# One-hot matrices of the early rows: from a compare on VectorE to Squares and a Relu on ScalarE

### What does this kernel compute?

```python
# layer 0
Wxh = x @ Wl.T + bl
h = silu(rbf @ Wf1.T + bf1)
f_ij = h @ Wf2.T + bf2
msg = f_ij * Wxh[dst]
agg = segment_sum(msg, src, num_segments=N)
y = x + agg                       # normalized, gamma, beta
x = layernorm(x + y_normalized)
# layer 1
msg = x[src] * edge_weight[:, None]
agg = segment_sum(msg, dst, num_segments=N)
h = relu((agg + x) @ W1 + b1) @ W2 + b2
x = layernorm(x + h)
```

### Which lines change?

ScalarE's `early_copies` negates the keys of a unit, then writes for each tile the squares of (0 to 127) minus the key, and turns the squares into a one-hot matrix with Relu(1 - square). The compare on VectorE and its call are gone. The matrices lie one tile after the other instead of interleaved, and TensorE reads them so.

```diff
+            minus_key = work[:, work_at + T * P + T * D:work_at + T * P + T * D + EARLY_MOST]
...
                     def early_copies(n):
                         rows = early_rows[n.slot][:, 0:n.tiles * RW // 2]
                         to = bass.ds(n.at, n.tiles)
+                        row_keys = rows.bitcast(BF16).rearrange("p (t w) -> p t w", w=RW)[:, :, 3 * D:3 * D + 2]
                         e.wait_ge(e_ld[n.slot], (n.number // S) * 16 + 16)
-                        e.copy(early_keys[:, :, to],
-                               rows.bitcast(BF16).rearrange("p (t w) -> p t w", w=RW)[:, :, 3 * D:3 * D + 2].rearrange("p t k -> p k t"))
-                        e.copy(early_ew[:, to], rows.rearrange("p (t w) -> p t w", w=RW // 2)[:, :, RW // 2 - 1]).then_inc(e_kc, 1)
+                        e.activation(minus_key[:, 0:n.tiles], row_keys[:, :, 0], ACT.Copy, scale=-1.0).then_inc(e_kc, 1)
+                        e.copy(early_keys[:, :, to], row_keys.rearrange("p t k -> p k t"))
+                        e.copy(early_ew[:, to], rows.rearrange("p (t w) -> p t w", w=RW // 2)[:, :, RW // 2 - 1])
+                        place = early_places[n.slot % 2]
+                        e.wait_ge(e_mm, n.number + S - 1)
+                        e.wait_ge(e_kc, n.number * 2 + 1)
+                        for t in range(n.tiles):
+                            last = e.activation(place[:, t * P:(t + 1) * P], iota[:, 1:P + 1], ACT.Square, bias=minus_key[:, t:t + 1])
+                        last.then_inc(e_kc, 1)
+                        e.wait_ge(e_kc, n.number * 2 + 2)
+                        e.activation(place[:, 0:n.tiles * P], place[:, 0:n.tiles * P], ACT.Relu, scale=-1.0, bias=1.0).then_inc(e_oh, 1)
...
# TensorE, early_sums
-                        place = early_places[n.slot % 2][:, 0:P * n.tiles].rearrange("p (n t) -> p n t", t=n.tiles)
+                        place = early_places[n.slot % 2]
                         for t in range(n.tiles):
                             for c in range(PARTS):
-                                last = e.matmul(early_sum, place[:, :, t], rows[:, t, c * D:(c + 1) * D],
+                                last = e.matmul(early_sum, place[:, t * P:(t + 1) * P], rows[:, t, c * D:(c + 1) * D],
...
# VectorE
-                    def early_onehot(n):
-                        e.wait_ge(e_kc, n.number + 1)
-                        e.wait_ge(e_mm, n.number + S - 1)
-                        place = early_places[n.slot % 2][:, 0:P * n.tiles].rearrange("p (n t) -> p n t", t=n.tiles)
-                        e.tensor_tensor(place, early_keys[:, 0:1, bass.ds(n.at, n.tiles)].broadcast_to([P, P, n.tiles]),
-                                        iota_rep[:, :, 0:n.tiles], ALU.is_equal).then_inc(e_oh, 1)
...
-                        if now and now.exists:
-                            early_onehot(now)
```

More of the change, by code:

```diff
@@ L1236, in early_total, with steady @@
                                         xs[:, at, :].rearrange("p b d -> p (b d)"), ALU.add)
-                    def steady(i, j, now=None, before=None):
+                    def steady(i, j, before=None):
                         if before and before.exists:
@@ L1265, in pass_ @@
                         for j in range(S):
-                            steady(i, j, unit(i, j, k, opening), unit(i, j, k, opening, 2))
+                            steady(i, j, unit(i, j, k, opening, 2))
                     block_onehot(0, 0)
@@ L1274, in _ @@
                     for j in range(S - 1):
-                        steady(passes - 1, j, unit(passes - 1, j, K, False), unit(passes - 1, j, K, False, 2))
+                        steady(passes - 1, j, unit(passes - 1, j, K, False, 2))
                     early_total(unit(passes - 1, S - 1, K, False, 2))
```

### What does the profiler show before the change?

How to read it: one execution, slowest core, us unless ns; L and a number is a source line. 1 busy time by engine, 2 the same in 40 slices (tenths; PEclk the granted TensorE clock), 3 DMA queues, 4 the chain that set the end, 5 groups by cost and what they waited for, 6 DMA issues and landing times. The chain is left out here.

```text
span 3336.3 us, 57622 instructions
## 1 busy us (share of the span) xinstructions
PE 2050.5 (61%) x18002; PEld 1372.5 (41%) x18002; DVE 2552.9 (77%) x4984; ACT 1002.0 (30%) x2288; POOL 2335.2 (70%) x2177
## 2 busy tenths in 40 slices
PE   2465555565555566666666666763783666658776
PEld 2122222222222223333344444443783555547776
DVE  6477777777777777778877787774875999988887
ACT  3122222222222222222222222221676666640001
POOL 0377777777777777777777777774334888868775
PEclk7688888878888878888888888885755677779998
DMA  9833333333333334444444444533664999989997
GB/s 300 218 102 94 94 94 94 94 94 96 96 97 94 95 115 127 127 132 131 138 137 144 137 152 147 151 114 119 196 174 134 354 359 360 357 323 401 392 397 281
DMA packets 261036, 605.79 MB, mean 182 GB/s; under 512 B 112671, under 2 KB 129951, under 8 KB 248199
## 3 DMA queue, kind: packets, MB, share of 16 engines
q1 hardware_dynamic: 167722, 376.15, 36.1%
q0 software_dynamic: 67488, 210.15, 17.0%
q10 hardware_dynamic: 25637, 17.04, 1.9%
HBM read 403.92 MB, written 199.25 MB: 181 GB/s over the span
## 5 line engine op out<-in xcount | busy, mean ns | idle before, releaser
L1307 POOL DMA_INDIRECT region_rows<-x_space,pos x1664 | 1654.0, 994 | 558.2 <-issue 500.7
L1111 PE MATMUL ps_cnt<-ident,work 128*128 128x128 f32 x832 | 177.9, 353 | 755.5 <-DVE work L1211 755.5
L1020 ACT CAST x_space<-ps_cnt 128x512 bf16<-128x512 f32 x208 | 121.9, 586 | 1469.3 <-PE ps_cnt L1111 1451.6
L1111 PEld LDWEIGHTS ps_cnt<-ident,work 128*128 128x128 f32 x832 | 116.8, 177 | 928.0 <-issue 928.0
L1200 DVE TENSOR_REDUCE rank<-work 128x8 f32<-128x784 f32 x208 | 323.4, 1555 | 21.4
L1104 PE MATMUL ps_fx<-work,w_wf 128*128 128x512 f32 x416 | 251.7, 689 | 93.4 <-ACT work L1010 91.8
L1216 DVE TENSOR_TENSOR work<-ps_cnt,x_space 128x512 f32<-128x512 f32 x208 | 143.9, 692 | 143.7 <-ACT x_space L1020 141.9
L1074 PE MATMUL ps_th<-x_space,w_wf 128*128 128x512 f32 x416 | 221.8, 616 | 15.4 <-DMA x_space<-rbf 15.4
L1097 PE MATMUL ps_fx<-work,x_space 128*64 128x512 bf16 x1248 | 225.6, 478 | 0.0
L1196 DVE TENSOR_TENSOR work<-onehot,ps_rank 128x784 f32<-128x784 bf16 x208 | 202.0, 971 | 7.3
L1180 DVE COPY x_space<-edges_space 128x16 f32 (+1 forms) x208 | 40.4, 194 | 214.5 <-DMA region_rows<-x_space,pos 214.3
(11 more groups left out here) (273 smaller groups left out, 5403.5 us busy)
## 6 DMA issues: line engine op xcount, KB each, us to landing
tmp_space<-key_rows SPq DMA_DIRECT2D x98, 576.0 KB
x_space<-rbf SPq DMA_DIRECT2D x104, 512.0 KB
tmp_space<-rel_rows SPq DMA_DIRECT2D x104, 512.0 KB
region_rows<-x_space,pos POOLq DMA_INDIRECT x1664
tmp_space<-region_rows SPq DMA_DIRECT2D x48, 441.0 KB, 4.0
tmp_space<-region_rows SPq DMA_DIRECT2D x25, 588.0 KB, 5.0
tmp_space<-region_rows SPq DMA_DIRECT2D x25, 539.0 KB, 4.5
run_rows<-x_space SPq DMA_DIRECT2D x30, 436.5 KB
```

Of the source, the lines that this page charges most:

```text
L1111: last = e.transpose(ps_cnt[:, t * P:(t + 1) * P], product[:, t * P:(t + 1) * P], ident[:, :])
L1307: e.indirect_dma_start(out=region_rows, out_offset=bass.IndirectOffsetOnAxis(ap=pos[j][:, t:t + 1], axis=0), in_=rows_f[j][:, t, :], in_of ...
```

### How long did it take before?

| | before |
|---|---|
| median time | 3338.47 us |
| the profiled execution, its own time | 3338.05 us |
| its span in the trace | 3336.3 us |
| VectorE (DVE) busy | 2552.9 us, 77% |
| GpSimd (POOL) busy | 2335.2 us, 70% |
| TensorE (PE) busy | 2050.5 us, 61% |
| ScalarE (ACT) busy | 1002.0 us, 30% |

### Did it help?

The edit hardly moved the run time (-0.23%).

The changed kernel takes 3330.86 us, the median of 26 executions, against 3338.06 us for the kernel before in 27. The ratio is 0.9977 with a 95% interval of 0.9970 to 0.9985: faster by about 7 us.

A forecast was written before the change was run, and what follows sets the result against it. GpSimd's scatters were taken to set the pace, 10.4 us a group of eight. VectorE's and ScalarE's changes were to fit in idle time, a sum near zero, with 2 us gained on scatters: 3336 us, within 3325 to 3347 us.

The forecast's parts named there:

- GpSimd sets the pace there: Among the early rows, GpSimd's eight scatters a group take 10.4 us and the other engines wait for it.
- VectorE's shorter list: VectorE loses one compare a group, 0.83 us at ten tiles, which only lengthens its idle time.
- ScalarE's part: ScalarE's added copy, Squares and Relu take 5.3 us at ten tiles, 6.3 at twelve, within 7.1 us idle a group.
- The way to a slower kernel: On ScalarE, Squares of 0.6 us overrun idle time by 1.8 us in 25 groups: 45 us, 3383 us; table reloads alike.
- the compare's share of the slower scatters: Among the early rows, scatters come every 1.304 us, not 1.286; at most 14 us from VectorE's compare, 2 us taken.
- no change: Whole kernel within 0.2% of the time before, chance 0.60; faster by over 0.2% had 0.25, slower 0.15.

### Why was the prediction right or wrong?

The main cause of the measured gain is that VectorE's compare no longer holds up GpSimd's scatters. The kernel went from 3338.06 to 3330.86 us (ratio 0.9977). The forecast was 3336 us, within 3325 to 3347 us: the time lies inside, but the gain of 7 us is over three times the 2 us forecast. GpSimd's 1664 scatters set the pace of the stage, and the 800 of them issued during the early rows lost 8.6 us of duration (their time above the usual 0.968 us went from 28.4 to 19.8 us). In the kernel before, 38 of them ended 0.84 us after a compare and carried 10.5 us of extra time.

- **GpSimd sets the pace there: right.** The idle time before its scatters stayed at 558 to 559 us, and the time followed their duration, 1654.0 to 1647.5 us.
- **VectorE's shorter list gains nothing by itself: right.** With the compare replaced by an operation of 0.87 us that reads one operand from PSUM, the kernel still gained (ratio 0.9965), so VectorE's free time is not what paid.
- **ScalarE's part fits in its idle time: right, with room.** A Square was put at 0.38 us; its record lasts 0.393 us, but ten of them follow each other in 3.03 us, 0.30 us each, since neighbours overlap. The Trainium skill, page "ScalarE: Activation LUTs", section "What ACT_TABLE_LOAD costs", gives about 280 ns plus 0.833 ns an element with such a bias and an overlap of about 93 ns; an estimate by it is 0.387 us for a Square and 0.29 us until the next, and this trace agrees. The Relu over 1280 elements took 1.27 us, inside the 1.2 to 1.4 us forecast. ScalarE's idle time fell from 7.1 to 2.6 us a group where it was forecast to fall to 1.8. Leaving the Squares and the Relu out of the changed kernel changed nothing (3327.65 against 3326.05 us).
- **The way to a slower kernel, a Square of 0.6 us or table reloads: did not happen.** The negated copy, Squares and Relu follow each other with no table load among them: the changed kernel's trace has seven, none between 106 and 2289 us.
- **The term that was mis-sized: the compare's share of the slower scatters.** The prediction saw that a scatter came every 1.286 us before the early rows and every 1.304 us with them, priced that at 14 us over 98 units, and then gave the compare only 2 us, on the argument that added transfers and other work carried most. It named no way in which a compare could slow a scatter. The 8.6 us measured are over half of the 14. Nor does the trace leave anything for the transfers: the time that long scatters took above 0.968 us rose by 0.022 us a scatter when the early rows began, at least as much as the whole slowing of 0.018 us, and nearly all of these scatters end 0.84 us after a VectorE operation. With the compare left out and every transfer kept (ratio 0.9962) the 800 scatters lost 9 us, and with 108 compares added where there were no early rows the kernel became 19 us slower (ratio 1.0057). That made "no change" the likeliest case when the kernel was faster by 0.23%. The timeline in hand could have sized it: a long scatter of 1.43 us stands beside a compare that had begun 0.10 us earlier, and one at 0.97 us beside a compare that began later.
- **What the forecast left out: phases shift.** VectorE's block one-hot (the compare of block numbers, in every group) cost these scatters 0.3 us before and 6.7 us after (4.5 to 7.6 us in all five traces without the compare, at most 0.7 us in the three with it), other operations less than before. Of the 10.5 us that the compare cost, 1.9 us came back so.

Which operations collide fits the Trainium skill, page "SBUF — State Buffer", section "Who interferes with whom": a VectorE instruction with two SBUF inputs contends with a GpSimd instruction that reads SBUF, one with at most one SBUF input outside the two-port modes does not. The runs agree: 39 of the 41 scatters that started under the compare with two SBUF operands became long, and none of 50 under its substitute with a PSUM operand. The same section says that whichever is issued first has the shared ports for the whole instruction, and the other waits. Here that held in one direction only: a compare that came first held the scatter, but with 108 compares added, the 14 that began within 0.13 us behind the start of a scatter took 0.81 to 0.85 us, like the others (0.82), and the scatters took their 0.97 us. The same section reports that `tensor_tensor` did not stall DMAs and infers that descriptor generation needs only the write side; for these indirect scatters the measurement says otherwise, and it decides. That the scatter's read of its row positions is what waits was not tried.

What stays open: the exact size of the collisions in one execution. It is a matter of phase, and a single trace is behind each sum of extra times. The stretch ahead of the early rows, the same in both kernels, has 9.4 and 10.7 us of it, and up to 13.4 us in the traces of the other kernels that leave it unchanged. Two kernels gained more time than their scatters lost: with the compare left out the time fell by 13 us by its ratio and the 800 scatters lost 9 us, and with the substitute that reads PSUM it fell by 12 us and they lost 6 us. The rest is not accounted for.

### What carries over to other kernels?

Where GpSimd issues indirect DMAs back to back and sets the pace, look at the spread of their durations and not only at its idle time: the long ones, each ending a fixed time after a VectorE operation, name what holds them up. Then move that operation to ScalarE, or give it an operand in PSUM; here both gave the same 0.2 to 0.4%. VectorE's idle time makes such an operation look free, and its price depends on the phase at which it meets the scatters, so an added operation that collides with nothing can still cost time (5 us for 108 of them here), most likely by moving others into the way.

### What did the runs show of the hardware that was not expected?

- A scatter of 0.97 us that starts under a VectorE operation with two SBUF operands ends 0.84 us after that operation: 1.43 us under a compare of 0.69 us, 1.56 us under one of 0.82 us. It holds for the low part (128x512, f32 and bf16 operands to bf16; 44 of 47 scatters that started under it became long) as well, and for one operation with a single data operand, the node window (`tensor_scalar`, 128x1024 bf16, 0.48 us; 25 of 31).
- The compare has to be there first: in the kernel before, 39 of 41 scatters that started under a compare became long, and none of the 16 on which a compare started within 0.13 us.
- VectorE's reductions and its operations with a PSUM operand hold nothing up: of 218 scatters that started under the reduction L1200 and 187 under the multiply L1196, one was over 0.99 us, at 0.997 us.
- Ten Squares of 128 elements with a bias by partition take 3.03 us though each record lasts 0.393 us.
- TensorE's weight loads from matrices that lie one tile after the other took 0.116 to 0.127 us against 0.161 to 0.162 us with columns nine to twelve elements apart (1700 to 2050 us). It gave no time that was needed: the gain was there as well with the compare left out and the columns as before.
